# Spreading the negated softmax maxima by two rounded matmuls over a high and a low diagonal

## The diff under test

The negated maxima are split into a rounded part `stat_hi` (fp32r) and the rest `stat_lo`. VectorE makes the diagonal of the rounded part; ScalarE makes that of the rest in four slices of 128x128, by copying the identity with a scale per partition. ROW becomes two fp32r matmuls with rounded ones, accumulated in the same bank. The low diagonal lies in the memory of `rows`, which holds the scaled queries until they are split. The rounded ones are made once, at VectorE's start.

```diff
-        diag = place("diag", [P, 4, P])
+        diag_lo = place("diag_lo", [P, 4, P], F32R, at=where[0])
+        ones_r = place("ones_r", [P, P], F32R)
+        diag_hi = place("diag_hi", [P, 4, P], F32R)
+        stat_hi = place("stat_hi", [P, 4], F32R)
+        stat_lo = place("stat_lo", [P, 4])
...
                     elif kind == "ROW":
+                        pe.wait_ge(*reach("ones_set", 1))
                         pe.wait_ge(self.sem("m_diag"), t.at("m_diag"))
                         if t.local("ROW"):
                             pe.wait_ge(self.sem("subs"), t.at("subs"))
-                        pe.matmul(banks[:, MAX_BANK, :], ones, flat(diag[:]), start=True, stop=True
+                        pe.matmul(banks[:, MAX_BANK, :], ones_r[:], flat(diag_hi[:]), start=True, stop=False)
+                        pe.wait_ge(self.sem("m_rest"), t.at("m_rest"))
+                        pe.matmul(banks[:, MAX_BANK, :], ones_r[:], flat(diag_lo[:]), start=False, stop=True
                                   ).then_inc(self.sem("m_row"), 1)
...
+                    elif kind == "NEG":
+                        act.wait_ge(self.sem("m_neg"), t.at("m_neg") + 3)
+                        act.wait_ge(self.sem("q_lo"), t.at("q_lo"))
+                        for h in range(4):
+                            nc.scalar.activation(diag_lo[:, h, :], ident, ACT.Copy, scale=stat_lo[:, h:h + 1]
+                                                 ).then_inc(self.sem("m_rest"), 1)
...
                         dve.wait_ge(self.sem("m_neg"), t.at("m_neg") + 1)
+                        nc.vector.tensor_copy(stat_hi[:], stat[:, 0:4]).then_inc(self.sem("m_neg"), 1)
+                        dve.wait_ge(self.sem("m_neg"), t.at("m_neg") + 2)
                         if e[1]:
+                            dve.wait_ge(self.sem("m_rest"), t.at("m_rest"))
                             dve.wait_ge(self.sem("m_row"), t.at("m_row"))
-                        nc.vector.tensor_tensor(diag[:], per_head(ident, 4, P), per_column(stat[:, 0:4], 4, P),
+                        minus(stat_lo[:], stat[:, 0:4], stat_hi[:]).then_inc(self.sem("m_neg"), 1)
+                        nc.vector.tensor_tensor(diag_hi[:], per_head(ident, 4, P),
+                                                per_column(stat_hi[:].bitcast(F32), 4, P),
                                                 ALU.mult).then_inc(self.sem("m_diag"), 1)
...
             dve.wait_ge(*reach("const_in", 16))
+            nc.vector.tensor_copy(ones_r[:], ones).then_inc(sem("ones_set"), 1)
             ln_dve(dve, 0)
```

More of the change, by code:

```diff
@@ L215 @@
     "TURN": {"work": 1, "m_turned": 1},
-    "NEG": {"m_neg": 1, "m_diag": 1},
+    "NEG": {"m_neg": 3, "m_diag": 1, "m_rest": 4},
     "ROW": {"m_row": 1},
@@ L242 @@
                   ("f_sign_ready", 1), ("f_exp", 1), ("f_rT_ready", 1), ("f_os_ready", 1), ("f_xT_ready", 1)],
-    "dve_steps": [("m_var", 1), ("m_a_ready", 1), ("m_x_sum", 1),
+    "dve_steps": [("ones_set", 1), ("m_var", 1), ("m_a_ready", 1), ("m_x_sum", 1),
                   ("e_weighed", 1), ("e_ratio", 1), ("e_neg_max", 1), ("e_choice", 1), ("e_x_sum", 1),
@@ L300, in build @@
         minus_half = place("minus_half", [TOK, 8])
+        diag_lo = place("diag_lo", [P, 4, P], F32R, at=where[0])
         rows = place("rows", [TOK, D])
         xln = rows
-        where[0] += P * 4
+        ones_r = place("ones_r", [P, P], F32R)
         shared = where[0]
```

## The program it belongs to

```python
scores = jnp.einsum('blkgd,bmkd->bkglm', q, k) * scale
attn = jax.nn.softmax(scores, axis=-1)
o = jnp.einsum('bkglm,bmkd->blkgd', attn, v).reshape(B, L, NHEAD * HDIM)
return o @ Wo + bo
```

## Baseline

| | |
|---|---|
| time, median of 3 (lowest to highest) | 1288.79 us (1287.33 to 1288.84) |
| profiled execution: time, span | 1287.14 us, 1285.4 us |
| TensorE matmul busy | 1218.6 us, 95% |
| VectorE, ScalarE busy | 716.0 us (56%), 616.3 us (48%) |
| mean granted TensorE clock | 0.978 of full speed |
| chain that ended last, by engine | PE 90%, DVE 5%, ACT 3%, issue 2% |
| ROW (L709) | 32 records for 16 matmuls, 592 to 812 ns each |
| its diagonal (L907) | 16 operations, 0.692 us each |

### Profiler output for the unedited kernel

How to read it: one execution, slowest core, us unless ns; L and a number is a source line. 1 busy time by engine, 2 the same in 40 slices (tenths; PEclk the granted TensorE clock), 3 DMA queues, 4 the chain that set the end, 5 groups by cost and what they waited for, 6 DMA issues and landing times.

```text
span 1285.4 us, 17189 instructions
## 1 busy us (share of the span) xinstructions
PE 1218.6 (95%) x6016; PEld 887.7 (69%) x6016; DVE 716.0 (56%) x1325; ACT 616.3 (48%) x1248; POOL 447.2 (35%) x367
## 2 busy tenths in 40 slices
PE   5999999999999897999999999999999778999996
PEld 5966767866655565697678678767864577787872
DVE  3476675366574353335644563465366277787882
ACT  3454463444553253334443543354445158787861
POOL 0043463334466000002332433243244115656550
PEclk9999999999999898999999999999999799999997
DMA  7012022022014537011110120202017168888810
GB/s 273 1 34 74 2 74 82 1 66 74 1 33 137 167 96 262 25 51 34 42 49 14 61 91 1 74 10 82 9 33 270 40 225 288 301 296 297 293 49 8
DMA packets 73232, 129.20 MB, mean 101 GB/s; under 512 B 6696, under 2 KB 17195, under 8 KB 72892
## 3 DMA queue, kind: packets, MB, share of 16 engines
q1 hardware_dynamic: 73148, 128.11, 30.2%
HBM read 127.77 MB, written 0.33 MB: 100 GB/s over the span
## 4 chain that ended last, share of the span: by engine, by line
PE 90%; DVE 5%; ACT 3%; issue 2%; POOL 0%; DMA 0%; POOLq 0%; SPq 0%; DVEq 0%; ACTq 0%
PE banks L720 17%; PE banks L481 12%; PE banks L482 12%; PE banks L483 12%; PE banks L747 5%; PE banks L660 4%; PE banks L1507 4%; PE banks L1567 4%; PE banks L1028 2%; PE banks L1547 2%; PE banks L526 2%; PE banks L709 1%; PE banks L737 1%; PE banks L1532 1%; PE banks L1533 1%
## 5 line engine op out<-in xcount | busy, mean ns | idle before, releaser
L965 POOL TENSOR_TENSOR total<-total,scores 128x512 f32<-128x512 f32 x237 | 307.4, 1297 | 287.7 <-ACT scores L816 276.9
L896 DVE TENSOR_TENSOR top<-top,banks 128x512 f32<-128x512 f32 x248 | 170.3, 687 | 271.7 <-ACT scores L811 270.4
L811 ACT ACTIVATE scores<-banks 128x512 f32<-128x512 f32 x264 | 157.4, 596 | 260.3 <-PE banks L483 258.0
L720 PE MATMUL banks<-scores,values 128*128 128x512 f32 x528 | 268.3, 595 | 1.8 <-ACT scores L816 1.8
L816 ACT ACTIVATE scores<-scores 128x512 f32<-128x512 f32 x264 | 165.2, 629 | 106.9 <-DVE scores L915 105.7
L915 DVE TENSOR_TENSOR scores<-scores,banks 128x512 f32<-128x512 f32 x264 | 177.1, 680 | 4.2 <-PE banks L709 3.5
L481 PE MATMUL banks<-q_hi,k_hi 128*128 128x512 f32 x264 | 165.0, 625 | 2.7 <-DVE q_lo L829 2.0
L720 PEld LDWEIGHTS banks<-scores,values 128*128 128x128 f32 x528 | 98.5, 189 | 36.5 <-ACT scores L816 9.3
L481 PE MATMUL banks<-wv_hi,ctx_hi 128*128 128x256 f32 x392 | 122.7, 313 | 0.0
L1744 POOL TENSOR_TENSOR gate_lo<-s_w,gate_hi 128x512 fp32r<-128x512 f32 x64 | 93.3, 1487 | 68.0 <-ACT gate_hi L1687 68.0
L483 PE MATMUL banks<-wv_hi,ctx_lo 128*128 128x256 f32 x392 | 110.8, 283 | 0.0
(11 more groups left out here) (268 smaller groups left out, 1995.4 us busy)
## 6 DMA issues: line engine op xcount, KB each, us to landing
s_w<-s_in SPq DMA_DIRECT2D x36, 1024.0 KB, 6.0
ring<-Wq SPq DMA_DIRECT2D x64, 256.0 KB, 3.9
ring<-Wo SPq DMA_DIRECT2D x64, 256.0 KB, 3.4
s_w<-s_out SPq DMA_DIRECT2D x16, 1024.0 KB, 5.7
m_wo<-m_wo SPq DMA_DIRECT2D x32, 256.0 KB, 2.9
s_acum<-acum_rows SPq DMA_DIRECT2D x16, 512.0 KB, 6.1
e_w<-e_w SPq DMA_DIRECT2D x6, 1024.0 KB, 9.6
scores<-ctxT SPq DMA_DIRECT2D x4, 1024.0 KB, 10.8
```

The costliest lines, as they stand in the source:

```text
L720: pe.matmul(banks[:, OUT_BANKS[g % 2], :], values[:, tile, kv * P:(kv + 1) * P], scores[:, u % SLOTS, :], start=(tile == 0), stop=(tile == ...
L811: nc.scalar.activation(scores[:, u % SLOTS, :], banks[:, u % SCORE_BANKS, :], ACT.Copy).then_inc(self.sem("s_kept"), 1)
L896: ins = nc.vector.tensor_tensor(top[:], top[:], s, ALU.max)
L965: ins = nc.gpsimd.tensor_tensor(total[:], total[:], s, ALU.add)
```

## Forecast, written ahead of the run

The prediction took a chain crossing TensorE, VectorE and ScalarE to bound the kernel at 16 boundaries: 16 x 0.49 = 7.8 us more, about 0.2 for rounding the ones, none given back, from 1288.8 to about 1296.5 us, range 1290.5 to 1301.0.

## Timing with the edit

The edit hardly moved the run time (+0.46%).

The changed kernel takes 1293.68 us (median of 6, 1291.66 to 1294.53) against 1287.47 us (6 runs, 1287.01 to 1288.84) for the kernel before: ratio 1.0046, 95% interval 1.0033 to 1.0058, so 6.2 us slower by the medians. The profiled execution took 1293.71 us with a span of 1291.9 us, 6.5 us longer than before.

What follows compares the result with a forecast made beforehand.

Steps and rivals of the forecast that it cites:

- TensorE's order makes each boundary pay: At each of 16 group boundaries TensorE, working in order, passes nothing else while waiting for a diagonal; subtraction 0.49 us later.
- Two small operations, about 0.4 us until the difference is there: On VectorE after the reduction: rounded copy and difference put the rest there about 0.4 us later, at 157.3.
- Four slices, 1.49 us as four times 0.373: ScalarE makes four 128x128 slices one after the other, 0.373 us each, 1.49 in all; low diagonal ends near 158.80.
- the last step: From the low matmul's start at 158.85 to the first subtraction at 159.28: 0.43 us, as for a rounded pass.
- The 1.92 us called the way from the reduction to the subtraction: In the boundary shown, before the change: 1.92 us claimed from the end of the reduction to the subtraction at 158.79.
- The 0.2 us for rounding the ones: One-time rounding of the ones at the kernel's start, claimed to add about 0.2 us.
- The lighter spread returns nothing: On TensorE, the saving of two rounded passes for one fp32 matmul lies inside the wait; none given back.
- The way to no loss, slices of 0.27 us: Slices at 0.27 us, TensorE freed for the query projection: subtraction within 0.1 us, about 1288 us; within 0.2% given 0.12.

## Looking back

### Why the prediction was right, and where its size was off

The forecast was slower, 1296.5 us within 1290.5 to 1301.0; the kernel took 1293.68 us, 6.2 us more than before where 7.8 had been worked out. Of the 2.8 us by which the forecast was high, 1.3 come from where it started: 1288.8, the median of three executions of the kernel before, where six give 1287.47.

The main cause of the loss is the low half of the spread, above all the wait for the low diagonal. That diagonal stands behind a longer chain, two small VectorE operations and then four ScalarE slices one after the other, and TensorE, which takes its work in order, stands until the last slice is written, at each of 16 boundaries: the low matmul's weight load waited 7.6 us for it in all. With the low matmul left out, and the small operations and all slices still made, the kernel took 1284.85 us: 8.8 us less than with it, and below the kernel before. So without the low matmul neither ScalarE's 20 us of added work nor the small operations leave a loss, since the single rounded pass saves more than the small operations cost. That run took out the low pass itself together with its wait; by the trace the wait is an estimated 0.46 us of the 0.70 that the two cost a boundary, and no run tells them apart.

**TensorE's order makes each boundary pay: right.** In the changed kernel the first subtraction starts 2.31 us after the reduction instead of 1.95, and the next matmul on TensorE 2.11 instead of 1.75: both 0.36 later, at boundary after boundary. The 14 stretches from one reduction to the next inside the two attentions grew by 5.07 us, 0.36 each, all at the full clock. Sixteen times 0.36 is 5.8 us of the 6.2 measured.

**Two small operations, about 0.4 us until the difference is there: right.** They end 0.40 us after the reduction. With these two operations alone added to the kernel before, the subtraction came 0.27 us later at an ordinary boundary and the kernel took 1292.94 us, 5.7 more (3.77 of them in the 14 stretches), so two operations of 0.17 us were not hidden by anything either.

**Four slices, 1.49 us as four times 0.373: this is the term that was mis-sized.** One slice does take 0.386 us in the trace, but the four take 1.28 us together, one every 0.298 us ((1.28 - 0.386) / 3), because each record overlaps the next. The Trainium skill says the same on its page "ScalarE: Activation LUTs", under "What ACT_TABLE_LOAD costs": about 93 ns more for each per-partition operand, and back-to-back operations that overlap by about as much. With its 186 ns and 0.833 ns for each of the 128 elements, one slice comes to 0.386 us and four in a row to an estimate of 1.26 us; the trace agrees with 0.386 and 1.28. The term was 0.21 us too large at each boundary; 0.10 of that was made up, by luck, by the last step, from the low matmul's start to the subtraction, which took 0.53 us and not 0.43. Net, 0.36 instead of 0.49 a boundary, 2.1 us too much over 16, where the sum was 1.6 us too high.

**Smaller slips, without weight in the result.** The 1.92 us called the way from the reduction to the subtraction run from the start of the diagonal (156.87 to 158.79); from the reduction's end, 156.84, they are 1.95. The 0.2 us for rounding the ones is named but not in the sum (1288.8 and 7.8 make 1296.6); the operation took 0.23 us at the start, and the first reduction ended no later for it, at 73.92 us against 74.01 before.

**The lighter spread returns nothing: true of this kernel, not of the idea.** One rounded matmul in place of the fp32 one, with nothing else changed, took 1282.25 us, 5.0 us less than before. From the spread's start to the next matmul is 0.31 us instead of 0.94. The saving was there to be had; the change spent it on the wait for the second half. It isn't had in full, because the first subtraction also stands behind VectorE's diagonal of the inverse sums: it starts 1.82 us after the reduction and hardly earlier than the 1.95 of before.

**The way to no loss, slices of 0.27 us: did not happen.** The slices came 0.298 us apart, nearer to 0.27 than to the 0.373 of the forecast, yet the low diagonal was done only 1.72 us after the reduction, when in the kernel before the whole spread ended at 1.91. Even four at 0.27 us would by estimate have ended at 1.52 (0.44 and 1.08), and with the 0.59 us from there to the subtraction that would be 2.11, still 0.16 later than the 1.95 of before.

What stays open: of the 6.5 us between the two spans 5.07 are in the 14 stretches, 1.26 in the stretch that holds the last boundary of the first attention and the two layers behind it, and the rest at the start and the end. Of those 1.26 us a boundary explains 0.36. In that stretch the granted clock fell in the changed kernel and not in the kernel before (0.74 against 1.00 from 387 to 400 us; the last section shows it); how much of the rest that explains was not isolated, and whether the change brought it about is not shown.

### What to carry to other kernels

Splitting an fp32 spread into a high and a low rounded pass was meant to shorten TensorE's work, but here, where the operand is on a chain that crosses engines, the time was set by when the last operand was written: count the added operations from the reduction on, not the passes saved. Where only a shift is spread that cancels anyhow, as a softmax maximum does, the low half isn't needed at all, and one rounded pass kept the gain (1282.25 us against 1287.23). For a run of small operations on one engine take the spacing of neighbours from the trace, not the length of one record times their number.

### What the runs showed of the hardware that was not expected

The granted clock of TensorE fell at one boundary in four of the five kernels traced, and the longer wait there, which suggests itself as the cause, came after the fall. In the last boundary of the first attention, where no projection of a next group fills the time, the kernel before held full speed (windows of 2 us; busy time by engine, then the granted clock, the DMA share and GB/s):

```profile
391.00:393.00 2.00, 1.97 (x4) 0.56 (x4) 1.38 (x3) 0.15 (x1) 0.00 (x0) 1.00 1.00 259
393.00:395.00 2.00, 1.47 (x4) 0.75 (x5) 1.89 (x3) 1.15 (x3) 0.61 (x1) 1.00 1.03 279
```

In all five kernels TensorE stood 1.50 us before the transposes there. Before the spread it then stood 0.72 us in the kernel before and 1.05 us in the changed one, and in the changed one the clock fell to 0.50, the 1.2 GHz level. TensorE's timeline of the changed kernel:

```profile
391.18 0.63 PE L706 MATMUL banks<-const,top 128*128 128x128 f32 x4 [1.50 <-DVE top L908]
391.65 0.95 PE L529 MATMUL banks<-const,total 128*128 128x1 f32 x8
393.64 0.77 PE L713 MATMUL banks<-diag_hi,ones_r 128*128 128x512 f32 x1 [1.05 <-issue]
```

The same stretch in windows:

```profile
392.40:392.60 0.20, 0.20 (x2) 0.11 (x1) 0.17 (x2) 0.00 (x0) 0.00 (x0) 1.00 1.05 348
392.60:392.80 0.20, 0.00 (x0) 0.00 (x0) 0.17 (x2) 0.00 (x0) 0.00 (x0) 0.76 0.84 348
...
393.00:395.00 2.00, 1.36 (x3) 0.89 (x4) 1.33 (x3) 1.25 (x4) 0.00 (x0) 0.50 1.02 303
395.00:397.00 2.00, 2.00 (x4) 0.69 (x3) 0.84 (x2) 0.63 (x1) 0.45 (x1) 0.50 1.07 296
```

The column sums ended at 392.60, and the clock fell between 392.60 and 392.80: the wait before the spread had hardly begun. With the small operations alone it fell earlier still, at about 390.8, while TensorE was busy with the column sums (390.10 to 391.19):

```profile
390.60:390.80 0.20, 0.20 (x4) 0.20 (x4) 0.20 (x1) 0.00 (x0) 0.00 (x0) 0.91 0.87 328
390.80:391.00 0.20, 0.20 (x3) 0.20 (x2) 0.19 (x1) 0.00 (x0) 0.00 (x0) 0.50 0.89 369
```

And with one rounded matmul TensorE stood 0.77 us before the spread, about as long as in the kernel before, and the clock fell all the same, at the end of that spread (387.08 to 387.55):

```profile
387.40:387.60 0.20, 0.15 (x1) 0.00 (x0) 0.20 (x1) 0.00 (x0) 0.00 (x0) 0.81 1.09 381
387.60:388.00 0.40, 0.05 (x1) 0.08 (x1) 0.40 (x2) 0.00 (x0) 0.00 (x0) 0.50 1.08 379
```

So the longer wait before the spread is not what brought the clock down; what decides whether it falls here is open. In the last boundary of the second attention it fell in all five.

What a fall costs there does show. In the changed kernel the spread of the inverse sums took 1.91 us instead of 1.04, and the first subtraction started 2.60 us after the reduction instead of 2.31. With the small operations alone the first subtraction started 3.17 us after the reduction there, and at the last boundary of the second attention, instead of 2.22. A trace of one execution can hold such a loss, or be spared it, whatever the edit, and a difference of two traces is read more safely in stretches at the same clock.
